# Scores and y of a graph attention kernel as split fp32r products, with a sparser mask product

## The edit

x and M are split into a high part, rounded to fp32r by a copy of ScalarE, and a low part, the rest by VectorE. The parts of x are stacked by DMA, high over low, in 128 partitions. y is made by a product (high over both parts of x, then the low part of M); its high part is copied out by ScalarE, the same product is made again with the high part taken off by a negative identity, and the rest is copied out as the low part. A scores tile of a head is then two fp32r products over 128 partitions and a pair over 64. Output layers keep fp32. The mask product is on two tiles of eight, not four, so magnitudes are on six tiles. x is turned in the bank `extra` and three jobs earlier. ScalarE's copies of y and of the mixed sums stand ahead of the magnitude of their step. Several buffers now share memory.

```diff
+MASKED = 4
...
+            def stack_x(n):
+                sp.wait_ge(s_xh, n + 1)
+                sp.wait_ge(s_xl, n + 1)
+                if n >= 2:
+                    sp.wait_ge(s_sc, NT * job_after(n - 2))
+                for a in range(2):
+                    sp.dma_start(x_pair[part(0), n % 2, half(a)].bitcast(F32), x_high[part(a), n % 2].bitcast(F32)
+                                 ).then_inc(s_xp[n % 2], 16)
+                    sp.dma_start(x_pair[part(1), n % 2, half(a)].bitcast(F32), x_low[part(a)].bitcast(F32)
+                                 ).then_inc(s_xp[n % 2], 16)
...
+            def project(j, last_too):
+                n = group(j)
+                for a in range(2):
+                    nc.tensor.matmul(small[:, a], m_hi[:, j % H].rearrange("p k c -> p (k c)"),
+                                     x_pair[:, n % 2, half(a)], start=True, stop=False)
+                for a in range(2):
+                    last = nc.tensor.matmul(small[:, a], m_lo[part(a), j % H].rearrange("p k c -> p (k c)"),
+                                            x_high[part(a), n % 2], start=False, stop=last_too)
+                return last
...
             def y_product(j):
...
+                project(j, True).then_inc(s_yp, 1)
+
+            def y_rest(j):
+                pe.wait_ge(s_neg, 1)
+                pe.wait_ge(s_yh, j + 1)
+                project(j, False)
                 for a in range(2):
-                    last = nc.tensor.matmul(small[:, a], m_table[part(a), j % H].rearrange("p k c -> p (k c)"),
-                                            x_turned[part(a), n % 2], start=True, stop=True)
-                last.then_inc(s_yp, 1)
+                    last = nc.tensor.matmul(small[:, a], minus[:], y_high[:, j % 2, half(a)], start=False, stop=True)
+                last.then_inc(s_yr, 1)
...
-                for a in range(2):
-                    last = nc.tensor.matmul(scores[:, g % 2, half(a)], y[part(a), j % 2, t * P:(t + 1) * P],
-                                            x_turned[part(a), n % 2], start=True, stop=(t % 2 == 1))
-                if t % 2 == 0:
+                masked = t % MASKED == 0
+                columns = slice(t * P, (t + 1) * P)
+                if j < HEADS:
+                    for a in range(2):
+                        nc.tensor.matmul(scores[:, g % 2, half(a)], y_high[:, j % 2, columns],
+                                         x_pair[:, n % 2, half(a)], start=True, stop=False)
+                else:
...
+                if j < HEADS:
+                    for a in range(2):
+                        last = nc.tensor.matmul(scores[:, g % 2, half(a)], y_low[part(a), j % 2, columns],
+                                                x_high[part(a), n % 2], start=False, stop=True)
                 last.then_inc(s_sc, 1)
...
+                if is_head(j + 1) and t == 3:
+                    y_rest(j + 1)
...
+            def y_low_copy(j):
+                act.wait_ge(s_yr, j + 1)
+                nc.scalar.activation(y_low[:, j % 2], small[:].rearrange("p a n -> p (a n)"), ACT.Copy).then_inc(s_yc, 1)
...
             def exp_tile(g):
-                if g % 2 == 0:
+                if g % MASKED == 0:
...
             for g in range(END):
                 j, t = g // NT, g % NT
-                if 0 <= g - LAG_ABS < TILES and (g - LAG_ABS) % 2 == 1:
+                if is_head(j + 1) and t == 2:
+                    y_copy(j + 1)
+                if is_head(j + 1) and t == 4:
+                    y_low_copy(j + 1)
+                if is_head(j - 2) and t == 6:
+                    copy_mixed(j - 2)
+                if 0 <= g - LAG_ABS < TILES and (g - LAG_ABS) % MASKED:
                     abs_tile(g - LAG_ABS)
...
+            def x_rest(n):
+                dve.wait_ge(s_xh, n + 1)
...
+                nc.vector.tensor_tensor(x_low[:], extra[:], x_high[:, n % 2].bitcast(F32), ALU.subtract).then_inc(s_xl, 1)
```

More of the change, by code:

```diff
@@ L77, in program @@
         w_head = mem.new("w_head", [P, H, D])
-        m_table = mem.new("m_table", [P, H, 2, C])
+        m_table, m_table_at = mem.here("m_table", [P, H, 2, C])
+        m_lo = mem.at(m_table_at, "m_lo", [P, H, 2, C], F32R)
         w_last, w_last_at = mem.here("w_last", [P, H, C])
@@ L385, in turn_graph @@
                 part = turned[:, :, cols]
-                for k, value in enumerate((NEAR_ONE, LARGE)):
-                    nc.vector.tensor_scalar(part[:, k::2], adj_hi[:, k::2, cols].bitcast(F32), 0.0, value, ALU.is_equal,
+                every = part.rearrange("p (a k) n -> p a k n", k=MASKED)
+                source = adj_hi[:, :, cols].bitcast(F32).rearrange("p (a k) n -> p a k n", k=MASKED)
+                for some, value in ((slice(0, 1), NEAR_ONE), (slice(1, MASKED), LARGE)):
+                    nc.vector.tensor_scalar(every[:, :, some], source[:, :, some], 0.0, value, ALU.is_equal,
                                             ALU.mult).then_inc(s_gz, 1)
@@ L525, in attention @@
     B, N, C, H, D, NT = (env[k] for k in ("B", "N", "C", "H", "D", "NT"))
-    graph, turned, w_head, m_table, w_last, ident, ones, out_bias, general, x1_dram = (
-        env[k] for k in ("graph", "turned", "w_head", "m_table", "w_last", "ident",
+    graph, turned, w_head, m_table, m_lo, w_last, ident, ones, out_bias, general, x1_dram = (
+        env[k] for k in ("graph", "turned", "w_head", "m_table", "m_lo", "w_last", "ident",
                          "ones", "out_bias", "general", "x1_dram"))
@@ L548, in attention @@
         ring = mem.new("ring", [P, RING, N])
[L549 to L552, removed]
+        m_hi = mem.new("m_hi", [P, H, 2, C], F32R)
+        x_pair, x_pair_at = mem.here("x_high_low", [P, 2, N], F32R)
+        x_high = mem.new("x_high", [P, 2, BANK], F32R)
+        y_high, y_high_at = mem.here("y_high", [P, 2, N], F32R)
+        y_low, y_low_at = mem.here("y_low", [P, 2, N], F32R)
+        minus = mem.at(env["w_last_at"] + 4 * H * C, "minus_ident", [P, P], F32R)
+        x_turned = mem.at(x_pair_at, "x_turned", [P, 2, N])
+        y = mem.at(y_high_at, "y", [P, 2, N])
+        mask = mem.new("mask", [P, NT // MASKED, N], F8, 1)
+        far = mem.at(env["w_last_at"] + 4 * H * C + 4 * P, "far", [P, P], BF16)
         max_b = mem.new("max_b", [P, 2, N])
@@ L556, in attention @@
         mixed_s = mem.new("mixed_s", [P, 2, BANK])
-        mixed_n = mem.new("mixed_n", [P, BANK])
         acted, acted_at = mem.here("acted", [P, N])
-        recip_b = mem.new("recip_b", [P, BANK])
-        h_acc = mem.new("h_acc", [P, BANK])
+        recip_b = mem.at(acted_at, "recip_b", [P, BANK])
+        h_acc, h_acc_at = mem.here("h_acc", [P, BANK])
+        x_low = mem.at(h_acc_at, "x_low", [P, BANK], F32R)
+        mixed_o = mem.at(y_low_at, "mixed_o", [P, BANK])
+        recip_o = mem.at(y_low_at + 2 * KB, "recip_o", [P, BANK])
         row_max = mem.new("row_max", [P, 2, P])
-        max_rows = mem.new("max_rows", [P, 2, P])
+        max_rows = mem.new("max_rows", [P, P])
         sums = mem.new("sums", [P, NT])
@@ L578, in attention @@
         s_xt = sem("x_turned")
-        s_xc = sem("x_turned_copied")
+        s_xh = sem("x_high_ready")
+        s_xl = sem("x_low_ready")
+        s_xp = [sem(f"x_high_low_stacked{k}") for k in range(2)]
+        s_neg = sem("minus_ident_ready")
+        s_mh = sem("m_high_ready")
+        s_ml = sem("m_low_ready")
         s_one = sem("x_rows_ones")
         s_yp = sem("y_product")
-        s_yc = sem("y_ready")
+        s_yh = sem("y_high_ready")
+        s_yr = sem("y_rest")
+        s_yc = sem("y_low_ready")
         s_sc = sem("scores_ready")
@@ L667, in store_max @@
                     sp.wait_ge(s_mxb[j % 2], 16 * (j // 2))
-                sp.dma_start(max_dram[j % 2], max_rows[0:NT, j % 2]).then_inc(s_mst, 16)
+                sp.dma_start(max_dram[j % 2], max_rows[0:NT]).then_inc(s_mst, 16)
             def spread_max(j):
@@ L700, in spread_recip @@
                 wait(sp, s_norm, q)
+                wait(sp, s_out1, q)
                 for a in range(2):
@@ L709, in load_h @@
                 sp.wait_ge(s_sc, NT * job_after(n - 2))
-                sp.dma_start(x_turned[:, n % 2], h_dram[i]).then_inc(s_hin, 16)
+                sp.dma_start(x_turned[:, n % 2, 0:BANK], h_dram[i]).then_inc(s_hin, 16)
                 sp.wait_ge(s_sc, NT * (j - 1) + 1)
@@ L716, in _ @@
             load_rows(0)
+            stack_x(0)
             for g in range(END):
                 j, t = g // NT, g % NT
-                if t == 0 and j < HEADS - H and j % H == 5:
+                if t == 0 and j < HEADS - H and j % H == 1:
                     load_rows(j // H + 1)
@@ L732, in _ @@
                     load_sums(j - 2)
+                if t == 7 and j < HEADS - H and j % H == 3:
+                    stack_x(j // H + 1)
                 if t == 4 and j >= H + 3 and (j - H - 3) % H == 0 and (j - H - 3) // H < B:
@@ L744, in _ @@
                     i = j - 3 - HEADS
```

(91 more changed lines are left out.)

5 lines of the change are left out of this document (2 added, 3 removed).

## What the kernel has to compute

```python
def gat_layer(x, graph, W, b):
    h = x @ W
    s = jnp.einsum('bnd,bmd->bnm', h, h) * graph
    s = jnp.where(s == 0.0, NEG_INF, s)
    a = jax.nn.softmax(s, axis=2)
    return jnp.einsum('bnm,bmd->bnd', a, h) + b

heads = jax.vmap(lambda W, b: gat_layer(flow_x, graph, W, b))(Wh, bh)   # 8 heads
x = jax.nn.leaky_relu(cat(heads), negative_slope=0.01)
out = jax.nn.leaky_relu(gat_layer(x, graph, W_out, b_out), negative_slope=0.01)

x = _layernorm(x + _L0_gnn_ref(x, adj, adj, w, bias))
x = _layernorm(x + _L1_gnn_ref(x, adj, Wh, bh, W_out, b_out))
```

## The kernel as it stood

| | before |
|---|---|
| median of 3 runs | 1976.78 us (1974.48 to 1979.73) |
| the profiled execution | 1976.66 us |
| its span | 1974.9 us |
| TensorE busy | 1799.0 us (91%) |
| VectorE busy | 1613.0 us (82%) |
| GpSimd busy | 1492.0 us (76%) |
| ScalarE busy | 1062.2 us (54%) |

### Profiler output for the unedited kernel

The page is one execution under the profiler, slowest core; times in us unless marked ns, Lnnn a source line. Parts: engine busy times, 40 slices in busy tenths (PEclk is TensorE's granted clock), DMA queues, the critical chain, the costliest instruction groups (busy, mean ns, idle before and its releaser), DMA issues.

```text
span 1974.9 us, 21088 instructions
## 1 busy us (share of the span) xinstructions
PE 1799.0 (91%) x7082; PEld 546.2 (28%) x7082; DVE 1613.0 (82%) x2113; ACT 1062.2 (54%) x1199; POOL 1492.0 (76%) x723
## 2 busy tenths in 40 slices
PE   3995599999999999999999999999999999886874
PEld 3774122222222222222222222222222222221221
DVE  2557798899989998889888998899889888666654
ACT  3100066666666666666666666666666556333232
POOL 0214199899989988899989998999889878555464
PEclk7997799999999999999999999999999999988887
DMA  7001001111111111111111111101111012211111
GB/s 154 1 16 23 26 28 39 44 39 41 37 44 44 39 33 43 46 38 34 33 57 37 34 38 49 39 33 44 43 40 39 33 49 65 69 33 38 43 38 33
DMA packets 85233, 81.62 MB, mean 41 GB/s; under 512 B 58818, under 2 KB 61442, under 8 KB 85124
## 3 DMA queue, kind: packets, MB, share of 16 engines
q1 hardware_dynamic: 73748, 76.88, 12.8%
q10 hardware_dynamic: 11376, 3.38, 1.1%
HBM read 73.11 MB, written 7.11 MB: 41 GB/s over the span
## 4 chain that ended last, share of the span: by engine, by line
PE 79%; DVE 5%; issue 2%; POOL 1%; ACT 1%; DMA 1%; SPq 0%; POOLq 0%; DVEq 0%; ACTq 0%
PE scores L791 29%; PE mixed L817 28%; PE scores L797 7%; PE small L776 3%; PE small L835 3%; PE extra L849 3%; PE extra L821 2%; PE small L856 1%; DVE recip_b L1071 1%; POOL ring L1008 1%; DVE junk L1143 1%; DVE ring L1147 1%; DMA max_b<-max_scratch 0%; ACT ring L927 0%; PE small L849 0%
## 5 line engine op out<-in xcount | busy, mean ns | idle before, releaser
L1008 POOL TENSOR_TENSOR ring<-ring,max_b 128x1024 f32<-128x1024 f32 x576 | 1349.7, 2381 | 199.9 <-DMA max_b<-max_scratch 199.4
L1143 DVE CUSTOM_DVE_ANT_0 junk<-scores,graph 128x1024 bf16<-128x1024 f32 x576 | 703.0, 1220 | 225.5 <-PE scores L791 125.1
L1147 DVE SCALAR_TENSOR_TENSOR ring<-scores,graph_turned 128x1024 f32<-128x1024 f32 x576 | 702.8, 1220 | 0.0
L817 PE MATMUL mixed<-ring,x_rows 128*64 128x512 f32 x2304 | 630.5, 626 | 61.3 <-DVE mixed_n L1076 43.0
L791 PE MATMUL scores<-x_turned,y 64*128 64x512 f32 x2304 | 648.5, 640 | 11.2 <-DVE ring L1147 10.1
L927 ACT ACTIVATE ring<-ring 128x1024 f32<-128x1024 f32 x288 | 302.3, 1050 | 223.2 <-POOL ring L1008 223.1
L791 PEld LDWEIGHTS scores<-x_turned,y 64*128 64x128 f32 x2304 | 180.0, 186 | 447.7 <-issue 327.1
L932 ACT ACTIVATE ring<-ring 128x1024 f32<-128x1024 f32 x288 | 300.2, 1043 | 0.0
L935 ACT ACTIVATE ring<-ring 128x1024 f32<-128x1024 f32 x288 | 300.2, 1042 | 0.0
L817 PEld LDWEIGHTS mixed<-ring,x_rows 128*64 128x64 f32 x2304 | 115.8, 136 | 424.5 <-issue 269.6
L797 PE MATMUL scores<-mask,far 128*128 128x512 fp8e4 x576 | 175.2, 386 | 0.0
(11 more groups left out here) (133 smaller groups left out, 902.5 us busy)
## 6 DMA issues: line engine op xcount, KB each, us to landing
max_b<-max_scratch SPq DMA_DIRECT2D x72, 512.0 KB, 3.7
recip_b<-recip_scratch SPq DMA_DIRECT2D x128, 128.0 KB, 2.9
graph<-in_adj SPq DMA_DIRECT2D x8, 512.0 KB, 8.8
y<-h_scratch SPq DMA_DIRECT2D x32, 128.0 KB, 3.1
x<-in_x ACTq DMA_DIRECT2D x8, 256.0 KB, 5.3
x_scratch<-rows SPq DMA_DIRECT2D x8, 256.0 KB, 2.5
x_rows<-x_scratch SPq DMA_DIRECT2D x16, 128.0 KB, 2.5
sum_scratch<-mixed_s SPq DMA_DIRECT2D x128, 2.0 KB
```

The source lines that it names most:

```text
L817: last = nc.tensor.matmul(mixed[part(a), :], x_rows[:, n % 4, t % (NT // 2), t // (NT // 2)], place(g)[:, half(a)], start=(t == 0), stop=( ...
L1008: nc.gpsimd.tensor_tensor(place(g), place(g), max_b[:, j % 2], ALU.subtract).then_inc(s_sub, 1)
L1143: nc.vector.tensor_tensor_reduce(out=junk[:], in0=scores[:, g % 2], in1=graph[:, t], scale=1.0, scalar=LOWEST, op0=ALU.mult, op1=ALU.max, ...
L1147: nc.vector.scalar_tensor_tensor(out=place(g), in0=scores[:, g % 2], scalar=TINY, in1=turned[:, t], op0=ALU.add, op1=ALU.mult).then_inc(s_ ...
```

## Forecast, written ahead of the run

TensorE was taken to set the pace, with relief only down to VectorE's 19.9 us: 64 heads x 1.15 = 74 us less, start about 8 us more, last jobs about 5 us less; 1905 us, 1855 to 1955 in 8 of 10.

## Timing with the edit

New time over old: 1.0258, so slower.

The kernel after the change takes 2027.88 us (median of 4 runs, 2025.59 to 2030.49) against 1976.8 us before: a ratio of 1.0258, 95% interval 1.0238 to 1.0279. It is 51 us slower.

A forecast was written before the change was run, and what follows sets the result against it.

The forecast's parts named there:

- TensorE at 19.8 us a head: Steady part: TensorE's load after the change, 22.05 - 1.1 - 2.1 + 0.9 = 19.8 us a head.
- That TensorE bounds a head: Steady part, before the change: TensorE sets the pace, busy for all 22.05 us of a head; VectorE is at 19.88.
- The scores tile at 0.80 us, 2.1 us back a head: TensorE's scores: a tile falls from 1.06 to 0.80 us, three steps and a shape change; eight tiles give back 2.1 us.
- the pair overlaps as forecast: Scores tile: if the pair over 64 rows overlaps, three steps, about 0.7 us; if not, about 1955 us in all.
- The y products at 0.9 us more: TensorE's y: the first product shrinks to about three steps, the second adds five; together 0.9 us more.
- The mask products at 1.1 us: TensorE, each head: two mask products of 0.54 us fall away, 1.1 us less.
- ScalarE as the pacemaker: Heads: added copy and magnitudes, with waits, set the pace; 23.2 us a head, 2050 us; slower by over 0.3%: chance 0.09.
- A head of 20.9 us: Steady part: four engines at 17.5 to 19.9 us, tied tile by tile, give 20.9 us, an us above the fullest.
- The start at 8 us more: Before the first score: splitting, stacking and the second y product make the start about 8 us longer.
- The last jobs at 5 us less: End of the kernel: the last jobs save about 5 us of mask products.

## Looking back

### Why the prediction was wrong

**The outcome and its cause.** 1905 us was forecast, 2027.88 us measured. TensorE paces the heads before and after the change, and the split of scores and y into fp32r products put more time on it than fp32 had taken: the scores gained nothing (8.39 us a head against 8.38), and y went from 0.96 to 2.75 us a head. With only the mask product halved and ScalarE's copies moved ahead the kernel before took 1912.57 us, so the rest of the change costs 115 us; with the second y product left out the changed kernel took 1935.15 us, so that product alone costs 93 us. The forecast had TensorE at 19.8 us a head; it came to 22.67. Of the 2.9 us between, the scores hold 2.1 and the y products 0.9; the product with the head's weights, 0.1 us shorter, takes a little back.

**That TensorE bounds a head** was right. In the kernel after it is busy for 22.67 of 22.67 us. That is a finding of the runs too: taking the second y product away shortened a head to 21.13 us while ScalarE kept all of its 17.07 us.

**The scores tile at 0.80 us, 2.1 us back a head, is the step that failed first.** It took the 0.22 to 0.23 us from one fp32r product to the next in the prologue, counted three of them, and added 0.1 us for a change of shape. Measured were 1.10 us. In the prologue's products with the graph one shape follows the same shape. In the heads, a tile changes shape three times: from the products with x (two column halves) to 128 partitions, to 64 partitions, and back. The same two fp32r products took 0.46 us among products of their shape, 0.57 us with another shape on one side and 0.66 us between other shapes. So a change of shape costs about 0.2 us here, about half of it on the last product ahead and half on the first one behind. Of its first and its last change the tile thus bears a half each, and the one inside it bears in full: three steps of 0.23 and two changes of 0.20 are 1.09 us, close to the measured 1.10. The fp32 tile had no change inside and bore one in all. With the low pair (the two products with the low part of y) made over all 128 partitions the tile was four products of one shape and took 1.12 us, four steps and one change, though the weights still changed inside it. With the low pair made twice a tile took just 0.23 us more, so the pair overlaps as forecast; it is the changes that were under-counted. The Trainium skill, "TensorEngine Tiling (Array Packing)", section "Tiling Modes", says that a change of the tiling mode, not just of the tile, drains TensorE. The traces agree in so far as each such change costs time, the 0.20 us just named; what the engine does in that time they do not show.

**The y products at 0.9 us more were half of the measured 1.79 us**, for the same reason. The first was counted as three steps and took 1.09 us, more than the fp32 pair's 0.96. The second was counted as five and took 1.66 us: five steps of 0.23 and, of three changes of shape, the two and a half that it bears make 1.65.

**The mask products at 1.1 us** were right in size (1.07 us), but whether they come through hangs on a part of the change that the sum did not price. With the mask part alone the kernel took 2020.3 us, 2.3% slower than before: the added magnitude waits for GpSimd, ScalarE's copy of the mixed sums stood behind it, and TensorE waited for the copy, 1.5 us a head. With the copies ahead, the time was 1912.57 us.

**ScalarE as the pacemaker**, the forecast's way to a slower end at 2050 us, lands near the measured time, but it is not what happened. A time so near to 2050 us is luck. ScalarE's load is 17.07 us of a head of 22.67, its y copies wait 2.0 and 1.2 us for TensorE, and its load was the same with the second y product left out (1935.15 us) and with the low pair of the scores left out (1890.97 us).

**A head of 20.9 us**, an us above the fullest engine, was not reached by the change. With the low pair of the scores left out, TensorE at 19.63 us, a head took 20.48 us on average, so the ties between the engines were put about 0.4 us too high.

**The start at 8 us more** was right up to the first score, which comes at 226.65 us after and at 217.47 us before, 9.2 us later. TensorE stands idle for 5.7 us there until the parts of x are split and stacked, against 0.7 us for the copy of x before; from the end of the split (214.96 us) to the first y product (219.31 us), the time of the stacking, it is 4.35 us. By the third head the loss is 15 us, most of the rest for the reason in the last section.

**The last jobs at 5 us less** were wrong: from the sixtieth head's turning of the row maxima to the end the kernel after takes 440.7 us against 437.7 before, 3 us more. With only the mask halved and the copies moved ahead it was 434.0 us, so the sparser mask does save 3.7 us there and the rest of the change takes more than that back. Where it does was not tried.

### What to carry to other kernels

A matmul in a mixed stream should be priced with its neighbours: its step in a run of its own shape, and some 0.2 us for each change of the array's shape, read from the trace where such a change stands. Here three steps of fp32r with one more change of shape took as long (1.10 us) as the fp32 pair that they replace (1.06 us), and a term that must be made again, such as the rest of y, has to be counted with its own changes. When one engine loses work in a step, look at what stands behind the work that another engine takes over: here the sparser mask gains 63 us with two of ScalarE's copies moved ahead, and loses 45 us with them in their old place.

### What the runs showed that was not expected

The granted clock of TensorE fell in the kernel after at the second head, where it had stayed up in the kernel before. First the kernel before, then the kernel after, by stretch: span, then busy us (instructions) of TensorE, its weight loads, VectorE, ScalarE and GpSimd, then TensorE's granted clock, the DMA share and GB/s:

```profile
235.00:245.00 10.00, 7.28 (x30) 2.23 (x26) 10.00 (x15) 1.29 (x2) 1.25 (x1) 1.00 0.14 54
245.00:260.00 15.00, 12.39 (x48) 3.24 (x48) 15.00 (x20) 7.70 (x9) 15.00 (x7) 1.00 0.01 1
```

```profile
235.00:245.00 10.00, 7.44 (x27) 3.19 (x26) 10.00 (x15) 1.02 (x1) 0.00 (x0) 0.95 0.00 0
245.00:260.00 15.00, 14.20 (x32) 6.47 (x32) 12.25 (x16) 1.71 (x3) 5.47 (x3) 0.50 0.11 37
```

In the stretch ahead TensorE waits for VectorE between tiles in both kernels and is busy for nearly the same share (7.28 and 7.44 of 10 us); then the clock of the kernel after stands at 0.50, the level of 1.2 GHz, for 15 us, and TensorE does 32 matmuls where it did 48. From the first to the second head's turning of the maxima 23.83 us pass against 19.33, so this stretch costs about 4.5 us. The fall does not come with the split as such: with the low pair over all partitions, which has the same split and both y products, the same stretch took 18.97 us at a granted clock of 0.96, and with the second y product left out it took 23.43 us. Why the clock falls in some of these kernels and not in others stays open.
